# A graph layer's edge loop: the weight product of a folded tile moved from the first to the third triple of the odd step

## The diff under test

`multiply_tile` stands ahead of the matmuls of `relate` at q = 2 of the odd step, where it was at q = 0; `finish_tile`, the last VectorE operation of the tile, moves with it from `rest` of q = 0 to `rest` of q = 2. Nothing is added or removed.

```diff
-                    def relate(i, q, c=None):
+                    def relate(i, q, odd, c):
 ...
                         at_least(pe, low_ready[r], n)
-                        if c is not None and q == 2:
-                            turn_tile(c)
-                        if c is not None and q == 0:
-                            multiply_tile(c)
+                        if c is not None:
+                            if odd:
+                                multiply_tile(c)
+                            else:
+                                turn_tile(c)
 ...
                             if exists(i, q):
-                                relate(i, q, c if q == (0 if odd else 2) else None)
+                                relate(i, q, odd, c if q == 2 else None)
 ...
                             if exists(i, q):
-                                rest(i, q, c if odd and q == 0 else None)
+                                rest(i, q, c if odd and q == 2 else None)
```

## The program it belongs to

```python
h = jnp.maximum(_layernorm(x, axis=-1), 0.0)
h_src = h_hc[src]
r_uv = r_hc[edge_type]
m = clifford_linear(h_src * r_uv, msg_w, msg_b)
gate = jax.nn.sigmoid(r_uv.reshape(r_uv.shape[0], -1) @ gate_w.T + gate_b)
m = m * gate[:, :, None]
norm = jnp.maximum(deg_src[src] * deg_dst[dst], 1.0) ** (-0.5)
m = m * norm[:, None, None]
h_agg = jax.ops.segment_sum(m, dst, num_segments=num_nodes)
h_out = clifford_linear(h_hc + h_agg, upd_w, upd_b)
return x + h_out.reshape(num_nodes, -1)
```

## Where the time went without the edit

| | |
|---|---|
| median of 3 runs | 2350.2 us |
| profiled execution, its own time | 2348.42 us |
| its span in the trace | 2346.7 us |
| mean granted TensorE clock | 0.981 |
| PE busy | 2241.1 us (96%) |
| DVE busy | 2023.2 us (86%) |
| ACT busy | 1880.0 us (80%) |
| POOL busy | 1646.6 us (70%) |

### Its profile

One profiled execution on the slowest core, in us unless ns is written; L12 is line 12 of the kernel. 1 busy time (PEld: TensorE's weight loads), 2 busy tenths in 40 slices (PEclk: granted clock), 3 DMA queues, 4 the chain that ended last, 5 costly groups with the idle time before them and its releaser, 6 DMA issues. The chain is left out here.

```text
span 2346.7 us, 55502 instructions
## 1 busy us (share of the span) xinstructions
PE 2241.1 (96%) x18731; PEld 2190.0 (93%) x18731; DVE 2023.2 (86%) x2734; ACT 1880.0 (80%) x2577; POOL 1646.6 (70%) x1711
## 2 busy tenths in 40 slices
PE   5899389999999999999999999999999999999999
PEld 4789289999999999999999999999999999999987
DVE  8898678888888888888888888888888888888877
ACT  6875478888888888888888888888888888888875
POOL 7733577777777777777777777777777777777731
PEclk9899689999999999999999999999999999999999
DMA  9244944554555555555555555555555555555536
GB/s 311 90 148 146 288 129 132 132 132 132 132 130 138 141 137 139 141 141 138 141 140 138 140 141 140 139 141 137 139 140 137 137 140 137 136 139 139 135 84 208
DMA packets 262813, 340.68 MB, mean 145 GB/s; under 512 B 35381, under 2 KB 210835, under 8 KB 262767
## 3 DMA queue, kind: packets, MB, share of 16 engines
q0 software_dynamic: 76768, 212.01, 34.3%
q1 hardware_dynamic: 180415, 122.83, 17.9%
q10 hardware_dynamic: 5584, 5.24, 0.8%
HBM read 299.66 MB, written 40.29 MB: 145 GB/s over the span
## 5 line engine op out<-in xcount | busy, mean ns | idle before, releaser
L956 POOL DMA_INDIRECT hrow<-h_tab,idx x1563 | 1478.5, 946 | 491.5 <-issue 463.0
L1105 PE MATMUL ps_rel<-table,one 128*128 128x258 f32 x12504 | 1610.2, 285 | 27.5 <-ACT one L1023 23.2
L1105 PEld LDWEIGHTS ps_rel<-table,one 128*128 128x128 f32 x12504 | 1544.8, 190 | 33.1 <-issue 30.7
L1015 ACT ACTIVATE one<-typ_b,rel_id 128x768 fp32r<-128x768 f16 x783 | 675.6, 929 | 2.9 <-DMA typ_b<-typ_row 2.9
L1219 DVE TENSOR_TENSOR ps_rel<-ps_rel,hrow 128x771 f32<-128x771 f32 x521 | 503.6, 967 | 191.4 <-PE ps_rel L1105 168.7
L1008 ACT CAST high<-ps_rel 128x771 fp32r<-128x771 f32 x521 | 419.5, 805 | 307.1 <-DVE ps_rel L1219 306.9
L1023 ACT ACTIVATE one<-one 128x2304 fp32r<-128x2304 f32 x261 | 557.3, 2135 | 0.0
L1225 DVE TENSOR_TENSOR low<-ps_rel,high 128x771 fp32r<-128x771 f32 x521 | 500.1, 960 | 40.5 <-ACT high L1008 23.6
L1124 PE MATMUL ps_sum<-high,member 128*128 128x258 f32 x1563 | 396.7, 282 | 2.4 <-DVE acc L1239 2.4
L1124 PE MATMUL ps_sum<-low,member 128*128 128x258 f32 x1563 | 395.9, 282 | 0.0
L1124 PEld LDWEIGHTS ps_sum<-high,member 128*128 128x128 f32 x1563 | 296.4, 190 | 2.6 <-issue 2.6
(11 more groups left out here) (140 smaller groups left out, 987.9 us busy)
## 6 DMA issues: line engine op xcount, KB each, us to landing
typ_b<-typ_row SPq DMA_DIRECT2D x261, 192.0 KB
hrow<-h_tab,idx POOLq DMA_INDIRECT x1563
base_out<-work SPq DMA_DIRECT2D x49, 256.0 KB, 2.1
work<-in_x SPq DMA_DIRECT2D x48, 256.0 KB, 2.9
acc<-in_x SPq DMA_DIRECT2D x6, 1792.0 KB, 15.3
h_tab<-acc SPq DMA_DIRECT2D x10, 899.5 KB, 10.5
acc<-base_out SPq DMA_DIRECT2D x50, 128.0 KB
out<-acc SPq DMA_DIRECT2D x50, 128.0 KB
```

Of the source, the lines that this page charges most:

```text
L956: nc.gpsimd.indirect_dma_start(rows, None, dram[table], bass.IndirectOffsetOnAxis(ap=index, axis=0)).then_inc(landed, 16)
L1015: last = nc.scalar.activation(one[:, g, k, :].rearrange("p (r n) -> p r n", r=TRI), typ_b[:, g, :, 0:2 * P], ACT.Abs, bias=t["rel_id"][:, ...
L1105: mm = nc.tensor.matmul(ps_rel[q % 2][:, m, 0:z.DM], one[:, g, k, col:col + P], t["table"][:, k, a, :], start=(k == 0 and a == 0), stop=(k ...
```

## Expected

TensorE was taken to pace the loop where the change acts, a ScalarE one-hot pass close behind. A 0.2 us wait less up to 0.1 us returned gave 0.1 us in 50 passes, 5 us: 2355 us, range 2347 to 2362.

## On the chip

Run time stayed within half a per cent, up by 0.27%.

The changed kernel takes 2354.76 us (median of 10 runs, 2353.35 to 2356.96) against 2348.32 us for the kernel before, run beside it. The ratio is 1.0027, with a 95% interval of 1.0017 to 1.0037: slower by about 6.4 us.

A forecast was written before the change was run, and what follows sets the result against it.

The forecast's parts named there:

- the moved product costs the same at both places: On TensorE at odd triples 0 and 2: the product takes 0.89 us in each of 50 passes at either place.
- the idle 0.29 us ahead of the product: TensorE's idle time before odd triple 0, said to come from the one-hot pass and to stay without the product.
- The counter-case: At odd triple 0 the idle 0.29 us goes with the product, 50 times: 2336 us; faster by over 0.2% had chance 0.12.
- The new wait: TensorE at odd triple 2, ready at 1230.48 but held by a late one-hot pass until 1230.68: about 0.2 us.
- the give-back: Behind the product at odd triple 2, VectorE gets slack and its multiplication's lateness goes, returning up to 0.1 us.
- The lateness of the multiplication of odd triple 2: VectorE's multiplication there was estimated to start about 0.1 us behind the matmuls; this was to go.
- the last VectorE operation of the tile fits in idle time: Moved to odd triple 2, this operation was to fit in VectorE's slack behind the product, with no cost added.

## Looking back

### Why the kernel got slower, and where the prediction was right and wrong

The main cause of the measured 6.4 us (2348.32 to 2354.76, ratio 1.0027) is a new wait of TensorE at triple 2 of the odd step: from odd triple 1 on to triple 2 it takes 3.736 us in place of 3.612 on average, and 3.71 to 3.76 in 49 of the 50 passes. The product itself costs 0.89 us at either place. At its old place it had also held back the type matmuls of odd triple 0, and VectorE used that time to finish the even step's work. Now those matmuls end before VectorE is free, its multiplication starts late, and with it the one-hot pass of ScalarE that is queued behind it and that TensorE needs for triple 2: TensorE starts 0.07 us after its end. Of the 0.110 us that a pass grows, 0.09 reach the multiplication of odd triple 3 through this wait (its 0.124 us, less 0.02 that TensorE gains behind the transpose and smaller differences); another 0.03 come from a sum on VectorE that starts late behind the tile's moved last operation, and 0.01 is gained behind them.

Three kernels show this. With VectorE made free at that place (the 0.48 us bias part moved behind odd triple 0), the changed kernel lost the wait (3.616 us) and most of the loss (0.070 of 0.110 us a pass; ratio to before 1.0005, interval 0.9996 to 1.0014). One more VectorE operation of 0.68 us at the end of the even step was absorbed whole by the kernel before (ratio 0.9994, 0.9985 to 1.0004), while it lengthened a pass of the changed kernel by 0.596 us, the whole kernel to 1.0145 of before.

Point by point:

- That the moved product costs the same at both places held: 0.888 and 0.887 us.
- That the idle 0.29 us ahead of the product belonged to the one-hot pass and would stay at odd triple 0 held: the interval is 3.980 us before and 3.978 after. The counter-case, in which it would go with the product and the kernel take 2336 us, did not occur.
- The new wait was forecast at 0.2 us and measured 0.124. The mechanism was right and the size too large. The estimate had VectorE's multiplication start 3.45 us behind the weight loads of odd triple 0, 0.04 us ahead of the recorded end of the operation before it (1226.71 against 1226.75 in the pass that was read); it starts 3.39 us behind them, as VectorE's records overlap by 0.08 us. The chain from there to the end of the one-hot pass takes 3.88 us, not 3.90.
- The step that failed is the give-back: the prediction had VectorE's slack behind the moved product return up to 0.1 us. TensorE does start even triple 0 sooner after odd triple 3, by 0.113 us, but it loses 0.116 us again two triples later, ahead of the transpose. The lateness of the multiplication of odd triple 2 that was estimated at 0.1 us did go (it started 3.408 us behind its weight loads before and 3.283 after), but the start of even triple 0 was not what the pass hung on, and TensorE does not pace the loop there. From the end of odd triple 3, VectorE works with hardly a gap to the multiplication of even triple 0, which comes 0.124 us later in the changed pass (26.625 us behind the transpose, against 26.501), and the one-hot pass behind it sets the transpose. An operation of 0.68 us put into this stretch of the kernel before lengthened a pass by 0.577 us, while TensorE's start of even triple 0 stayed where it was.
- The claim that the last VectorE operation of the tile fits in idle time at its new place held for the operation and missed what comes with it. One triple later VectorE's sum into the nodes starts 0.167 us late. Most of that is absorbed ahead of the next operation, where VectorE had idled 0.055 us before and now doesn't, but in the changed kernel the stretch from the multiplication of odd triple 3 to that of even triple 0 grows by 0.035 us (3.700 to 3.735). Before, the same gap stood at odd triple 1, outside the stretch that sets the pass. With that operation moved alone, the stretch grew by 0.042 us and the pass by 0.010 (ratio 1.0003, 0.9994 to 1.0012), as other intervals were shorter.

The too large wait, the give-back that did not count and the late sum that was left out nearly cancelled: 0.2 - 0.1 = 0.1 us a pass was forecast, and 0.110 was measured. The predicted 2355 us was right by its sum and not by its terms. There is luck in the base as well: the 5 us were added to 2350.2 us, the median of three runs, while the kernel before took 2348.32 us beside the changed one, so that the measured difference is 6.4 us. With the wait taken away a pass is still 0.040 us longer than before; that is the late sum, with which the stretch behind odd triple 3 takes 3.762 us there in place of 3.700. Why the sum starts late stays open, and so do the 0.02 us that TensorE gains between the transpose and even triple 2 (0.191 to 0.169).

"Perfetto Trace Analysis" in the Trainium skill (Optimization Strategies) advises to work on the engines that block the critical path when the matmul engine waits for them. This case's trace agrees: freeing VectorE ahead of the multiplication of odd triple 0 took TensorE's wait away (3.736 to 3.616 us). It adds a caution: VectorE is busy 86% of the span before and after, and that share does not tell that 0.68 us more of it costs nothing at the end of the even step and 0.577 us at the end of the odd one.

### What to carry to other kernels

A block of work on the engine that paces a stretch (here TensorE) is also slack for the engines that feed it. Before moving it, look at what they finish in its shadow. The length of the block (0.89 us) less their idle time just before the next hand-over (0.62 us of VectorE) is a first estimate of how late they will be, here 0.27 us; 0.124 us of wait came of it, since VectorE's records overlap by 0.08 us and the one-hot pass had ended 0.05 us sooner than TensorE needed it. And a gain in one interval counts only if the next hand-over doesn't hang on another engine's chain; follow that chain to the end of the loop's body before adding up the intervals.

### What the runs showed of the hardware

- VectorE's records overlap: an operation that follows without a wait starts about 0.08 us before the recorded end of the one before. So the sum over 512 elements, recorded with 0.68 us, delayed the next multiplication by only 0.593 us. "Perfetto Trace Analysis" in the Trainium skill (Optimizing Scalar/DVE Operations) says that an operation of VectorE on SBUF has about 60 ns of overhead beside its elements and that the profile shows more, because the write's acknowledgement overlaps with the next instruction. An estimate from that overhead and the 0.96 GHz that the page has for the engine (Engine Utilization), with one element a cycle assumed, is 512 / 0.96 + 60 = 593 ns; it agrees with the measured delay.
- One triple behind the tile's last VectorE operation, at either place of it, VectorE's sum into the nodes starts late with nothing in the profile that it waits for: by 0.15 us on average at odd triple 1 before, by 0.167 at odd triple 3 after, by 0.154 there with that operation moved alone. Over all seven kernels the averages are 0.09 to 0.19 us. The cause was not looked for.
- The transpose starts 0.20 us behind the end of the one-hot pass that releases it in both kernels (30.335 to 30.539 before, 30.452 to 30.649 after, within the pass), the product and the type matmuls 0.07 us behind theirs. Why was not tried.
